# A four-layer graph network on 50000 nodes: source rows found by a link table instead of scattered back

## The chip, the cores and the metric

The kernel runs on one core of one Trainium2 chip. The metric is the device time of one execution in microseconds (us), the median of several executions. TensorE (PE) multiplies matrices, VectorE (DVE) and ScalarE (ACT) work on vectors, GpSimd (POOL) does vector work too and starts the indirect DMAs here, SyncE (SP) starts the plain DMAs.

## The reference

There are N = 50000 nodes with 128 float32 features each, and 25000 edges, already in the order of their destination. Four layers follow each other, each a layer norm, a relu, a message passing step along the edges and a residual. The first two matter here.

```python
h = jnp.maximum(_layernorm(x, axis=-1), 0.0)
x = x + _L0_gnn_ref(h, src, dst, L0_gnn_W1, L0_gnn_b1, L0_gnn_W2, L0_gnn_b2, 0)
h = jnp.maximum(_layernorm(x, axis=-1), 0.0)
x = x + _L1_gnn_ref(h, edge_index, edge_type_8, L1_gnn_W, L1_gnn_root, L1_gnn_bias, L1_gnn_gamma, L1_gnn_beta)
...
# _L0_gnn_ref: two graph convolutions with a relu between them
    loops = jnp.arange(N, dtype=src.dtype)
    s = jnp.concatenate([src, loops])
    d = jnp.concatenate([dst, loops])
    h = x @ W
    deg = jax.ops.segment_sum(jnp.ones(d.shape, dtype=x.dtype), d, num_segments=N)
    dinv = jnp.where(deg > 0, jax.lax.rsqrt(deg), jnp.zeros_like(deg))
    norm = dinv[s] * dinv[d]
    msgs = h[s] * norm[:, None]
    out = jax.ops.segment_sum(msgs, d, num_segments=N)
    return out + b
# _L1_gnn_ref: one matrix per relation, mean over the edges of a relation, batch norm, mish
    h = jnp.einsum('ni,rio->rno', x, W)
    ...
    msgs = h[edge_type, src] / counts[edge_type, dst][:, None]
    agg = jax.ops.segment_sum(msgs, dst, num_segments=N)
    out = agg + x @ root + bias
    mu = jnp.mean(out, axis=0)
    var = jnp.var(out, axis=0)
    out = (out - mu) * jax.lax.rsqrt(var + EPS) * gamma + beta
    return out * jnp.tanh(jax.nn.softplus(out))
```

The third layer (a message and an update network) and the fourth (attention by edge) are untouched by the change. `L0` is the first layer; its result with the residual is called x1 below, and the second layer's output before the batch norm is called o.

## The kernel before

The edges are cut into T = 196 tiles of 128, the nodes into 98 groups of 512. C = 128 is the width of a row, HI = 392 the number of node blocks of 128. The program is a chain of phases, and each starts when the one ahead has ended on all engines.

*The sort* (`sort_edges`, line 127) puts the edges in two orders, by destination (order 0) and by source (order 1). A histogram loop comes first. The main loop then takes one tile of edges a step and both orders in it: DVE builds masks, PE counts with them, ACT keeps a running copy, DVE picks the place of each edge (`got`), and POOL, in `put`, casts the 128 places to integers (L361), copies the two numbers that travel with each edge (L362) and scatters these 128 rows of 8 bytes into a table in DRAM (`pairs_dram`, L367). Each of these steps waits for the one ahead of it, POOL's DMA also for its own cast and copy. Two `got` buffers let DVE run ahead by one pick in each order. `edge_tables` (line 378) reads the sorted rows back and makes the index tables. A place in the sorted order is called a slot, tile t holding slots 128 t to 128 t + 127.

*The first node pass* (`nodes_first`, line 798) does what needs no edge: by groups of 512 nodes it stores four tables with one row a node, the rows h, g, x1 and o as they would be if the node had no edge coming in. SP stores them with DMAs at L842, in pieces of 2 KB, four rows each.

*Three edge passes* (`edges_first`, `edges_second`, `edges_third`: e1, e2, e3) then correct what edges change. Slots in order 0 run over edges sorted by destination, so that the edges of one destination are neighbours. A tile is gathered by source (POOL, an indirect DMA of 128 rows of 512 bytes, L1060), PE sums rows of equal destination by a mask matmul and carries the running sum over to the next tile (`sums`, L1088 and L1089, with ACT's copy `totsb` at L1095), and what follows makes the new row. The last slot of a destination has its complete sum. Only such a last slot is right, and POOL scatters its row to the row of that node in the node table (L1066, where an index past N - 1 drops the other slots). The next pass gathers its sources out of this table.

- e1 gathers h by source and x by destination, makes g and scatters it to `g1_dram`; SP stores x and g by slot too.
- e2 gathers g by source, loads x and g by slot with SP (L1319, L1321), makes x1, scatters it to `x1_dram` and stores it by slot (L1315).
- e3 gathers x1 by source, loads x1 by slot (L1443), makes o and scatters it to `o_dram`.

Each engine runs its own software pipeline over the tiles, in `Stages`: at step i, a piece of work with lag a handles tile i - a. Rings of LONG = 8 buffers and counting semaphores keep the order (`w.done`, `w.freed`, `w.landed` and `w.drained` are waits for a step done, a buffer free, a transfer in and a transfer out). POOL's step in e1 is the scatter of lag 6, then the two gathers of lag 0; in e2 the scatter of lag 6, then the gather; in e3 the scatter of lag 9, then the gather.

*The second node pass* (`nodes_second`, line 1745) reads the tables o (L1798) and x1 (L1801), again in pieces of 2 KB, finishes the second layer and does the third's node part; the later edge passes e4 to e6 do the rest.

## Time and profile before

| | |
|---|---|
| time, median of 3 executions | 6418.55 us (6417.73 to 6421.22) |
| the profiled execution's own time | 6417.43 us |
| its span in the profile | 6415.6 us |
| PE, DVE, ACT, POOL busy in the span | 71%, 66%, 39%, 67% |
| first and last table store of the first node pass | 1199.9 and 1788.1 us |
| first and last scatter of e1 | 1809.2 and 2552.4 us |
| first gather and last scatter of e2 | 2560.5 and 3075.2 us |
| first gather and last scatter of e3 | 3087.5 and 3853.9 us |
| first and last load of o in the second node pass | 3887.7 and 4569.9 us |

The span is what the profiler sees between the first and the last instruction; some 2 us of the execution lie around it. Instructions are named by their line in the kernel, so an indirect gather on L1060 stands for several passes, which differ by tile names: e_GS<-h_dram and e_XD<-in_x are e1's, e_GS<-g_dram is e2's, e_XX<-x_dram is e3's. The granted clock (PEclk) is 1.00 at 2.4 GHz and 0.50 at 1.2 GHz; a value between them is a mean over both.

### The profile page before, as it was taken

To read this page: it belongs to the slowest core of one execution; us is meant where nothing else is said; L and a number is where in the kernel's file an instruction comes from. 1 tells how busy PE (TensorE), PEld (TensorE's weight loads), DVE (VectorE), ACT (ScalarE), POOL (GpSimd) and SP (SyncE) were. 2 spreads that over 40 slices of the span, in tenths; PEclk is the share of its full clock that TensorE was granted. 3 is DMA by queue.
4 is the path that set the end of the run, shared out by engine and by line. 5 is a ranking of instruction groups with operands and counts; after the bars stand their busy time and mean duration, and the time that the engine had idled before them with its cause. 6 is when DMAs were issued, how large, how long until landed. Compare 5 with 4: busy or idle time off the path is not lost. (4 is left out here: it accounts for less than half of the span.)

```text
span 6415.6 us, 108189 instructions
## 1 busy us (share of the span) xinstructions
PE 4572.0 (71%) x22420; PEld 3273.5 (51%) x22420; DVE 4237.9 (66%) x18463; ACT 2478.7 (39%) x6573; POOL 4269.3 (67%) x5400
## 2 busy tenths in 40 slices
PE   7666664599977777788799995777777777756620
PEld 2222222477755555666566664555566666645510
DVE  8766666666644444555799995778755555589930
ACT  0122221477733333222344446888722222234410
POOL 0455556466667777777566664677678888777767
PEclk9999997799955555777899997888878888855555
DMA  0000000366622222444111114555422222122222
GB/s 6 0 0 0 0 0 5 133 218 220 214 87 81 81 81 77 119 120 121 53 47 48 48 43 137 176 174 172 146 69 67 66 66 67 59 70 76 76 78 82
DMA packets 548654, 542.30 MB, mean 85 GB/s; under 512 B 96294, under 2 KB 402578, under 8 KB 548132
## 3 DMA queue, kind: packets, MB, share of 16 engines
q1 hardware_dynamic: 447780, 361.56, 17.9%
q0 software_dynamic: 100352, 175.05, 9.8%
q8 instruction: 173, 2.83, 0.2%
q14 instruction: 349, 2.86, 0.2%
HBM read 258.86 MB, written 295.61 MB: 86 GB/s over the span
## 5 line engine op out<-in xcount | busy, mean ns | idle before, releaser
L367 POOL DMA_INDIRECT pairs_dram<-so_travels,so_place x392 | 381.7, 974 | 358.6 <-DVE so_got L251 262.9
L1095 ACT COPY e_totsb<-e_tot 128x128 f32<-128x128 f32 x980 | 256.5, 262 | 769.3 <-PE e_tot L1089 753.6
L1072 PE MATMUL e_krow<-ident,key 128*128 128x128 f32 x1960 | 514.3, 356 | 32.9 <-DVE e_totsb L1056 32.9
L1089 PE MATMUL e_tot<-e_totsb,e_carry 128*128 128x128 f32 x1960 | 522.1, 361 | 0.0
L303 PE MATMUL so_pick<-so_base,so_lo_t 128*128 128x392 f32 x784 | 385.6, 576 | 187.0 <-DVE so_got L251 184.4
L345 ACT COPY so_base<-so_run 128x392 f32<-128x392 f32 x392 | 190.2, 485 | 843.2 <-PE so_run L307 674.2
L1060 POOL DMA_INDIRECT e_XX<-out,index x392 | 386.0, 985 | 136.7 <-issue 67.9
L1079 DVE TENSOR_SCALAR e_same<-e_krow,key 128x128 f32<-128x128 f32 x980 | 335.5, 342 | 204.2 <-PE e_krow L1072 200.2
L1072 PEld LDWEIGHTS e_krow<-ident,key 128*128 128x128 f32 x1960 | 432.3, 272 | 33.8 <-DVE e_totsb L1056 33.8
L1089 PEld LDWEIGHTS e_tot<-e_totsb,e_carry 128*128 128x128 f32 x1960 | 436.8, 275 | 0.0
L1557 PE MATMUL e_rel<-w_rel,e_HT 128*128 128x512 f32 x784 | 384.9, 613 | 65.7 <-DVE e_PM L1483 65.7
L251 DVE CUSTOM_DVE_ANT_0 so_picked<-so_pick,so_one_hi 128x392 f32<-128x392 f32 x392 | 218.9, 559 | 287.8 <-POOL so_place L361 287.8
L1088 PE MATMUL e_tot<-e_MSG,e_same 128*128 128x128 f32 x784 | 247.6, 409 | 206.2 <-DVE e_MSG L2227 168.2
L1080 DVE TENSOR_SCALAR e_carry<-e_krow,key,last 128x128 f32<-128x128 f32 x980 | 393.7, 402 | 0.0
L1088 PE MATMUL e_tot<-e_GS,e_same 128*128 128x128 f32 x784 | 271.9, 445 | 150.2 <-DMA e_GS<-g_dram,index 96.6
L1066 POOL DMA_INDIRECT o_dram<-e_O,index x196 | 198.2, 1011 | 228.3 <-DVE e_O L1473 212.7
L1060 POOL DMA_INDIRECT e_XX<-x_dram,index x196 | 281.4, 1436 | 70.9 <-issue 59.2
L2024 DVE SCALAR_TENSOR_TENSOR e_YG<-e_y,e_b_mv,spread 128x128 f32<-128x128 f32 x196 | 68.8, 351 | 386.6 <-POOL e_b_rs L768 386.6
L1115 DVE BATCH_NORM_STATS2 e_ln_six<-e_XD 128x6 f32<-128x128 f32 x196 | 57.7, 294 | 375.2 <-DMA e_XD<-in_x,index 375.1
L1088 PEld LDWEIGHTS e_tot<-e_GS,e_same 128*128 128x128 f32 x784 | 177.1, 281 | 245.4 <-DMA e_GS<-g_dram,index 137.3
L1088 PEld LDWEIGHTS e_tot<-e_MSG,e_same 128*128 128x128 f32 x784 | 157.8, 252 | 264.1 <-DVE e_MSG L2227 214.4
L303 PEld LDWEIGHTS so_pick<-so_base,so_lo_t 128*128 128x128 f32 x784 | 125.6, 201 | 281.3 <-issue 188.0
(409 smaller groups left out, 15539.6 us busy)
## 6 DMA issues: line engine op xcount, KB each, us to landing
n_X<-in_x SPq DMA_DIRECT2D x97, 256.0 KB
h_dram<-n_H SPq DMA_DIRECT2D x97, 256.0 KB
x_dram<-n_X SPq DMA_DIRECT2D x97, 256.0 KB, 2.1
g_dram<-n_G SPq DMA_DIRECT2D x97, 256.0 KB, 2.5
o_dram<-n_O SPq DMA_DIRECT2D x97, 256.0 KB, 3.2
n_O<-o_dram SPq DMA_DIRECT2D x97, 256.0 KB
n_X<-x_dram SPq DMA_DIRECT2D x97, 256.0 KB
xh_dram<-n_X SPq DMA_DIRECT2D x97, 256.0 KB
```

What stands on the lines that cost most here:

```text
L251: dve.tensor_tensor_reduce(picked[:, o, :], pick_ps[o][:, 0:HI], one_hi[:, c, o, :], 1.0, 0.0, ALU.mult, ALU.add, got[:, o, :]).then_inc(p ...
L303: pe.matmul(pick_ps[o][:, 0:HI], lo_t[:, c, o, :], base[:, o, :], start=True, stop=False, skip_group_check=True)
L367: pool.indirect_dma_start(k.pairs[o], bass.IndirectOffsetOnAxis(ap=place[q][:, 0:1], axis=0), travels[q][:, :], None).then_inc(put_out[q], 16)
L1060: pool.indirect_dma_start(tile, None, table, bass.IndirectOffsetOnAxis(ap=self.k.index[:, self.o, t, which:which + 1], axis=0))\
L1066: pool.indirect_dma_start(table, bass.IndirectOffsetOnAxis(ap=self.k.index[:, self.o, t, 2:3], axis=0), tile, None, bounds_check=N - 1, oo ...
L1072: pe.matmul(banks[b % 2][:, 0:P], self.k.key[:, self.o, t + 1:t + 2].to_broadcast([P, P]), self.k.ident[:, :], start=True, stop=True).then ...
L1079: dve.tensor_scalar(self.same[b][:, :], banks[b % 2][:, 0:P], self.k.key[:, self.o, t + 1:t + 2], None, ALU.is_equal)
L1080: dve.tensor_scalar(self.carry[b][:, :], banks[b % 2][:, 0:P], self.k.key[:, self.o, t:t + 1], self.k.last[:, :], ALU.is_equal, ALU.mult). ...
L1088: pe.matmul(banks[b % 2][:, 0:C], self.same[b][:, :], rows, start=i == 0, stop=False)
L1089: pe.matmul(banks[b % 2][:, 0:C], self.carry[b][:, :], self.totsb[(b - 1) % self.L][:, :], start=False, stop=True).then_inc(self.w["tot"], 1)
L1095: act.copy(self.totsb[b][:, :], banks[b % 2][:, 0:C]).then_inc(self.w["totsb"], 1)
L1557: last = pe.matmul(rel[h][:, :], HT[b][:, 0, :], k.w_rel[:, h * 4:h * 4 + 4, :].rearrange("c r d -> c (r d)"), start=True, stop=True)
```

## The change

The source rows of the next pass are no longer brought into the node table. A link says where a node's row stands: in the node table, if no edge comes in, or else at the node's last slot in the slot table, which is appended to the node table.

- The sort makes a table `linked` with one number a node (the node itself, or N plus its last slot), five DVE operations over 392 columns. SP stores it to `linked_dram`. POOL waits for it ahead of the main loop. In the main loop POOL starts one more indirect DMA a step (`look_up`), a gather of 128 numbers of 4 bytes by the edges' sources, two steps ahead of their use, into a third column of order 0's numbers. The copy of the travelling numbers goes, and with it its two waits on POOL; the DMA reads the numbers in place, and rows of order 0 have 12 bytes. POOL's loop is unrolled. Two transposes, a copy and a cast bring the links back in sorted order (`linked_i`).
- e1 and e2 scatter nothing. e2 gathers by `linked_i` out of `g1_dram`, which now holds N node rows and the slot rows behind them. x1 and o share one table `ox_dram` of rows [o, x1] with 1 KB each. e2 stores by slot rows of [0, x1], so that the store is 128 KB a tile.
- e3 gathers rows of 1 KB from there and uses their second half. SP loads x1 by slot a second time, into the output tile, with lag 5, once the scatter of the tile that had the buffer is out. POOL's scatter writes o and x1 as one row of 1 KB, and waits for that load too.
- The first node pass stores o and x1 as halves of the rows of `ox_dram`, so in pieces of 512 bytes; the second node pass loads them so.

```diff
-        numbers = sb("numbers", [P, T, 2, 2])
+        numbers = [sb(f"numbers{o}", [P, T, 3 - o]) for o in range(2)]
         H = T // 2
-        rows_back = sb("rows_back", [H, 2, 2, P, 2])
+        rows_back = [sb(f"rows_back{o}", [H, 2, P, 3 - o]) for o in range(2)]
+        node_id_i, node_id, linked = sb("node_id_i", [P, HI], I32), sb("node_id", [P, HI]), sb("linked", [P, HI])
+        place_f, place_i = sb("place_f", [P, T]), sb("place_i", [P, T], I32)
...
+            dve.scalar_tensor_tensor(place_f[:, :], lo[:, 1, :], float(HI), hi[:, 1, :], ALU.mult, ALU.add)\
+                .then_inc(digits, 1)
+            dve.wait_ge(digits, 7)
...
+            dve.tensor_copy(place_i[:, :], place_f[:, :]).then_inc(digits, 1)
             for o in range(2):
-                dve.scalar_tensor_tensor(numbers[:, :, o, 0], node_f[:, o, :], float(R), type_f[:, :],
+                dve.scalar_tensor_tensor(numbers[o][:, :, 0], node_f[:, o, :], float(R), type_f[:, :],
                                          ALU.mult, ALU.add).then_inc(digits, 1)
-                dve.tensor_copy(numbers[:, :, o, 1], node_f[:, 1 - o, :]).then_inc(digits, 1)
+                dve.tensor_copy(numbers[o][:, :, 1], node_f[:, 1 - o, :]).then_inc(digits, 1)
...
+            dve.wait_ge(ids_ready, 1)
+            link(dve.tensor_copy(node_id[:, :], node_id_i[:, :]))
+            link(dve.scalar_tensor_tensor(linked[:, :], picked[:, 0, :], N - 1.0, node_id[:, :], ALU.add, ALU.subtract))
+            link(dve.tensor_scalar(hist[:, 1, :], hist[:, 0, :], 0.5, None, ALU.is_gt))
+            link(dve.tensor_tensor(linked[:, :], linked[:, :], hist[:, 1, :], ALU.mult))
+            dve.tensor_tensor(linked[:, :], linked[:, :], node_id[:, :], ALU.add).then_inc(linked_ready, 1)
...
+            sp.wait_ge(linked_ready, 1)
+            sp.dma_start(k.linked_at.rearrange("(p h) w -> p (h w)", h=HI), linked[:, :]).then_inc(linked_out, 16)
...
-            pool.wait_ge(digits, 13)
-
-            def put(r, first=False):
-                for c in range(2):
-                    for o in range(2):
-                        q, t = c * 2 + o, r * 2 + c
-                        n = t * 2 + o + 1
-                        pool.wait_ge(pick_read, n + 4)
-                        if not first:
-                            pool.wait_ge(put_out[q], r * 16)
-                        pool.sem_inc(turn, 1)
-                        pool.tensor_copy(place[q][:, :], got[:, o, :]).then_inc(got_free, 1)
-                        pool.tensor_copy(travels[q][:, :], numbers[:, bass.ds(t, 1), o, :].rearrange("p a w -> p (a w)"))\
-                            .then_inc(put_ready, 1)
-                        pool.wait_ge(put_ready, n)
-                        pool.wait_ge(got_free, n + 2)
-                        pool.sem_inc(turn, 1)
-                        pool.indirect_dma_start(k.pairs[o], bass.IndirectOffsetOnAxis(ap=place[q][:, 0:1], axis=0),
-                                                travels[q][:, :], None).then_inc(put_out[q], 16)
-
-            put(0, first=True)
-            with pool.Fori(1, T // 2) as r:
-                put(r)
+            pool.iota(node_id_i[:, :], pattern=[[GROUP, NG], [1, J]], base=0, channel_multiplier=J).then_inc(ids_ready, 1)
+            pool.wait_ge(digits, 15)
+            pool.wait_ge(linked_out, 16)
+
+            def look_up(t):
+                pool.indirect_dma_start(numbers[0][:, t, 2:3], None, k.linked_at,
+                                        bass.IndirectOffsetOnAxis(ap=place_i[:, t:t + 1], axis=0))\
+                    .then_inc(linked_in[t % 4], 16)
+
+            look_up(0)
+            look_up(1)
+            for t in range(T):
+                if t + 2 < T:
+                    look_up(t + 2)
+                for o in range(2):
+                    q, n = t % 2 * 2 + o, t * 2 + o + 1
+                    pool.wait_ge(pick_read, n + 4)
+                    if t >= 2:
+                        pool.wait_ge(put_out[q], t // 2 * 16)
+                    pool.tensor_copy(place[q][:, :], got[:, o, :]).then_inc(got_free, 1)
+                    pool.wait_ge(got_free, n + 2)
+                    if o == 0:
+                        pool.wait_ge(linked_in[t % 4], 16 * (t // 4 + 1))
+                    pool.indirect_dma_start(k.pairs[o], bass.IndirectOffsetOnAxis(ap=place[q][:, 0:1], axis=0),
+                                            numbers[o][:, t, :], None).then_inc(put_out[q], 16)
...
+    def gather_linked(self, pool, tile, table, t, b, move):
+
+        pool.indirect_dma_start(tile, None, table, bass.IndirectOffsetOnAxis(ap=self.k.linked_i[:, t:t + 1], axis=0))\
+            .then_inc(self.w.moves[move][b], 16)
...
-                if at := s.at(6, i, b0):
-                    t, b, n = at
-                    w.done(pool, "go", n)
-                    p.scatter(pool, k.G1, GO[b][:, :], t, b, "go_out")
...
-            s.each(pool, step, 6)
-            w.drain(pool, "go_out", T)
+            s.each(pool, step, 0)
...
-                    sp.dma_start(tile_rows(k.slot_x2, t), XO[b][:, :]).then_inc(w.moves["slot_x"][b], 16)
+                    sp.wait_ge(blank, L)
+                    sp.dma_start(tile_rows(k.OX[N:N + T * P, :], t), XO[b][:, :]).then_inc(w.moves["slot_x"][b], 16)
...
-                    p.scatter(pool, k.X1, XO[b][:, :], t, b, "xo_out")
...
-                    p.gather(pool, GS[b][:, :], k.G1, 0, t, b, "g_in")
-
-            s.each(pool, step, 6)
-            w.drain(pool, "xo_out", T)
+                    p.gather_linked(pool, GS[b][:, :], k.G1, t, b, "g_in")
...
+            for b in range(L):
+                dve.memset(XO[b][:, 0:C], 0.0).then_inc(blank, 1)
...
-                    dve.tensor_tensor(XO[b][:, :], y[b % 2][:, 0:C], XD[b][:, :], ALU.add).then_inc(w["xo"], 1)
+                    dve.tensor_tensor(XO[b][:, C:2 * C], y[b % 2][:, 0:C], XD[b][:, :], ALU.add).then_inc(w["xo"], 1)
...
-                    sp.dma_start(XX[b][:, 1, :], tile_rows(k.slot_x2, t)).then_inc(w.moves["x_in"][b], 16)
-
-            s.each(sp, step, 0)
+                    sp.dma_start(XD[b][:, :], tile_rows(k.slot_x2, t)).then_inc(w.moves["x_in"][b], 16)
+                if at := s.at(5, i, b0):
+                    t, b, n = at
+                    w.drained(sp, "o_out", b, n)
+                    sp.dma_start(OX[b][:, C:2 * C], tile_rows(k.slot_x2, t)).then_inc(w.moves["x1_in"][b], 16)
+
+            s.each(sp, step, 5)
...
-                    p.scatter(pool, k.O, O[b][:, :], t, b, "o_out")
+                    w.landed(pool, "x1_in", b, n)
+                    p.scatter(pool, k.OX[0:N, :], OX[b][:, :], t, b, "o_out")
...
-                    p.gather(pool, XX[b][:, 0, :], k.X1, 0, t, b, "g_in")
+                    p.gather_linked(pool, XS[b][:, :], k.OX, t, b, "g_in")
...
-                for lag, table, tile, size, done, move in ((9, k.O, O, 4, "o", "o_out"), (6, k.X1, X1, 4, "x1", "x1_out"),
+                for lag, table, tile, size, done, move in ((9, k.OX[:, 0:C], O, 4, "o", "o_out"), (6, k.OX[:, C:2 * C], X1, 4, "x1", "x1_out"),
...
-                    sp.dma_start(at("O", g)[0:rows], node_rows(k.O, g, rows)).then_inc(w.move("o_in", g), 16)
+                    sp.dma_start(at("O", g)[0:rows], node_rows(k.OX[:, 0:C], g, rows)).then_inc(w.move("o_in", g), 16)
...
-                    sp.dma_start(at("X1", g)[0:rows], node_rows(k.X1, g, rows)).then_inc(w.move("x1_in", g), 16)
+                    sp.dma_start(at("X1", g)[0:rows], node_rows(k.OX[:, C:2 * C], g, rows)).then_inc(w.move("x1_in", g), 16)
...
-        k.pairs = [nc.dram_tensor(f"pairs{o}_dram", (P * T, 2), F32, kind="Internal").ap() for o in range(2)]
+        k.pairs = [nc.dram_tensor(f"pairs{o}_dram", (P * T, 3 - o), F32, kind="Internal").ap() for o in range(2)]
+        k.linked_at = nc.dram_tensor("linked_dram", (P * HI, 1), F32, kind="Internal").ap()
...
+        k.G1 = nc.dram_tensor("g1_dram", (N + T * P, C), F32, kind="Internal").ap()
+        k.OX = nc.dram_tensor("ox_dram", (N + T * P, 2 * C), F32, kind="Internal").ap()
...
+        k.slot_g, k.slot_x2 = k.G1[N:N + T * P, :], k.OX[N:N + T * P, C:2 * C]
```

## Rows read from the trace of the kernel before

**Rows 1.** Busy time by stretch: sort, first node pass, e1, e2, e3, second nodes.

```profile
core 0: us, PE busy (x) PEld busy (x) DVE busy (x) ACT busy (x) POOL busy (x), PEclk, DMA share, GB/s
200.00:1060.00 860.00, 569.72 (x1931) 243.38 (x1929) 567.52 (x2313) 186.97 (x386) 503.65 (x1160) 0.94 0.01 0
1200.00:1780.00 580.00, 531.00 (x3740) 427.77 (x3741) 400.63 (x2106) 458.44 (x964) 378.36 (x668) 1.00 0.63 217
1800.00:2540.00 740.00, 584.93 (x1930) 411.63 (x1929) 345.91 (x1743) 268.62 (x965) 563.08 (x575) 0.50 0.29 81
2565.00:3065.00 500.00, 402.54 (x1926) 311.00 (x1926) 275.08 (x965) 102.28 (x386) 379.71 (x382) 0.75 0.43 120
3100.00:3840.00 740.00, 674.66 (x3448) 449.90 (x3449) 738.16 (x2884) 305.28 (x1153) 465.14 (x377) 1.00 0.16 46
3910.00:4650.00 740.00, 547.21 (x2990) 426.45 (x2991) 581.22 (x2308) 617.36 (x1053) 508.96 (x576) 0.84 0.53 167
```

**Rows 2.** Timeline of POOL in the sort (start and duration in us).

```profile
start us, us, engine line op out<-in xcount [idle before <-releaser]
600.64 0.97 POOL L367 DMA_INDIRECT pairs_dram<-so_travels,so_place  x1 [0.96 <-DVE so_got L251]
601.62 0.20 POOL L361 CAST so_place<-so_got 128x1 int32<-128x1 f32 x1
601.74 0.19 POOL L362 COPY so_travels<-so_numbers 128x2 f32 x1
602.80 0.97 POOL L367 DMA_INDIRECT pairs_dram<-so_travels,so_place  x1 [0.87 <-POOL so_travels L362]
```

**Rows 3.** Waits of DVE in the sort's main loop: total us, times, longest.

```profile
DVE so_picked L251 <- POOL so_place L361: 285.8, 197, 2.4
```

**Rows 4.** Timeline of POOL in e1.

```profile
2120.04 0.94 POOL L1060 DMA_INDIRECT e_XD<-in_x,index  x1 [0.30 <-ACT e_GO L1272]
...
2123.89 0.94 POOL L1060 DMA_INDIRECT e_XD<-in_x,index  x1 [0.31 <-ACT e_GO L1272]
```

**Rows 5.** Timeline of POOL in e2.

```profile
2699.67 1.01 POOL L1066 DMA_INDIRECT x_dram<-e_XO,index  x1 [0.30 <-issue]
...
2702.27 1.01 POOL L1066 DMA_INDIRECT x_dram<-e_XO,index  x1 [0.30 <-issue]
```

**Rows 6.** Groups of POOL instructions: busy us, mean ns, idle before, releasers.

```profile
L367 POOL DMA_INDIRECT pairs_dram<-so_travels,so_place x392 | 381.7, 974 | 358.6 <-DVE so_got L251 262.9 <-POOL so_travels L362 85.1 <-issue 10.6
...
L1060 POOL DMA_INDIRECT e_XX<-x_dram,index x196 | 281.4, 1436 | 70.9 <-issue 59.2 <-SPq L671 11.4 <-ACT e_H L1592 0.3
```

**Rows 7.** Timeline of PE, and of ACT, at the head of e1.

```profile
1805.44 0.77 PE L1088 MATMUL e_tot<-e_GS,e_same 128*128 128x128 f32 x2 [0.21 <-issue]
...
1808.74 0.55 PE L1088 MATMUL e_tot<-e_GS,e_same 128*128 128x128 f32 x1 [0.21 <-issue]
...
1806.73 0.27 ACT L1095 COPY e_totsb<-e_tot 128x128 f32<-128x128 f32 x1 [0.81 <-PE e_tot L1089]
```

**Rows 8.** Busy time in short stretches of e1 and e2.

```profile
1802.00:1825.00 23.00, 20.13 (x67) 14.35 (x67) 11.91 (x64) 8.64 (x32) 16.25 (x18) 0.50 0.27 74
2574.00:2578.00 4.00, 3.75 (x26) 2.82 (x24) 3.16 (x12) 1.23 (x5) 3.09 (x4) 1.00 0.50 133
2606.00:2611.50 5.50, 5.50 (x24) 4.76 (x25) 3.00 (x10) 1.06 (x4) 4.28 (x5) 0.50 0.31 85
```

**Rows 9.** Timeline of PE at two places in e2.

```profile
2575.34 0.46 PE L1088 MATMUL e_tot<-e_GS,e_same 128*128 128x128 f32 x2
...
2577.05 0.46 PE L1088 MATMUL e_tot<-e_GS,e_same 128*128 128x128 f32 x2
...
2608.41 0.63 PE L1088 MATMUL e_tot<-e_GS,e_same 128*128 128x128 f32 x2
...
2610.84 0.42 PE L1088 MATMUL e_tot<-e_GS,e_same 128*128 128x128 f32 x1
```

**Rows 10.** Timeline of SP in e2.

```profile
2700.31 0.43 SPq L1319 DMA_DIRECT2D e_XD<-slot_x_dram  x1
```

**Rows 11.** Timeline of POOL at the end of e2.

```profile
3087.55 0.99 POOL L1060 DMA_INDIRECT e_XX<-x_dram,index  x1 [11.39 <-SPq L671]
```

**Rows 12.** Timeline of POOL in e3.

```profile
3402.68 1.01 POOL L1066 DMA_INDIRECT o_dram<-e_O,index  x1 [1.03 <-DVE e_O L1473]
```

More of the change, by code:

```diff
@@ L146, in sort_edges @@
         place = [sb(f"place{q}", [P, 1], I32) for q in range(4)]
-        travels = [sb(f"travels{q}", [P, 2]) for q in range(4)]
         one_lo = sb("one_lo", [P, 2, 2, P], BF16)
@@ L267, in _ @@
                     link(dve.tensor_copy(k.sorted[:, o, w, :], row_ps[o][:, w * T:(w + 1) * T]))
+            link(dve.tensor_copy(k.linked[:, :], pick_ps[0][:, 0:T]))
         @block.tensor
@@ L324, in _ @@
                         at = w * T + half * H
-                        last = pe.transpose(row_ps[o][:, at:at + H], rows_back[:, o, half, :, w], k.ident[0:H, 0:H])
+                        pe.transpose(row_ps[o][:, at:at + H], rows_back[o][:, half, :, w], k.ident[0:H, 0:H])
+            for half in range(2):
+                last = pe.transpose(pick_ps[0][:, half * H:(half + 1) * H], rows_back[0][:, half, :, 2], k.ident[0:H, 0:H])
             last.then_inc(turned_back, 1)
@@ L460, in _ @@
                 link(dve.tensor_copy(k.index[:, o, :, o], idx[:, o, :]))
+            link(dve.tensor_copy(k.linked_i[:, :], k.linked[:, :]))
             dve.wait_ge(flat_in, 16)
@@ L1109, in __init__, with stats @@
         self.ve, self.iv, self.rs = (sb(n, [P, S]) for n in ("ve", "iv", "rs"))
-    def stats(self, dve, X, b, n):
+    def stats(self, dve, rows, b, n):
         self.w.freed(dve, self.name + "_mv", n)
         for s in range(self.S):
-            last = dve.bn_stats(self.six[b][:, s, :], X[:, s, :])
+            last = dve.bn_stats(self.six[b][:, s, :], rows[s])
         last.then_inc(self.w[self.name + "_six"], 1)
@@ L1269, in step @@
                     w.done(act, "y", n)
-                    w.drained(act, "go_out", b, n)
                     w.drained(act, "slot_g", b, n)
@@ L1335, in step @@
                     w.freed(pool, "tot", n)
-                    p.gather(pool, GS[b][:, :], k.G1, 0, t, b, "g_in")
-            s.each(pool, step, 6)
-            w.drain(pool, "xo_out", T)
+                    p.gather_linked(pool, GS[b][:, :], k.G1, t, b, "g_in")
+            s.each(pool, step, 0)
         @block.vector
@@ L1539, in step @@
                     w.done(pe, "osq", n)
-                    for c, src in enumerate((O, OSQ)):
-                        last = pe.matmul(stat[:, c:c + 1], src[b][:, :], k.is_last[:, t:t + 1], start=False, stop=True,
+                    for c, src in enumerate((OX[b][:, 0:C], OSQ[b][:, :])):
+                        last = pe.matmul(stat[:, c:c + 1], src, k.is_last[:, t:t + 1], start=False, stop=True,
                                          skip_group_check=True)
@@ L1576, in step @@
                     w.freed(act, "st", n)
[L1577 removed]
+                    act.activation(OSQ[b][:, :], OX[b][:, 0:C], ACT.Square).then_inc(w["osq"], 1)
                 if at := s.at(8, i, b0):
@@ L2348, in program @@
         table = lambda name: nc.dram_tensor(name, (N, C), F32, kind="Internal").ap()
-        k.H0, k.G1, k.X1, k.O = (table(n) for n in ("h0_dram", "g1_dram", "x1_dram", "o_dram"))
+        k.H0 = table("h0_dram")
+        k.G1 = nc.dram_tensor("g1_dram", (N + T * P, C), F32, kind="Internal").ap()
+        k.OX = nc.dram_tensor("ox_dram", (N + T * P, 2 * C), F32, kind="Internal").ap()
         k.XH = nc.dram_tensor("xh_dram", (N, 2 * C), F32, kind="Internal").ap()
         slots = lambda name: nc.dram_tensor(name, (T * P, C), F32, kind="Internal").ap()
-        k.slot_x, k.slot_g, k.slot_x2 = (slots(n) for n in ("slot_x_dram", "slot_g_dram", "slot_x2_dram"))
+        k.slot_x = slots("slot_x_dram")
+        k.slot_g, k.slot_x2 = k.G1[N:N + T * P, :], k.OX[N:N + T * P, C:2 * C]
         constants(nc, k)
```

44 lines of the change are left out of this document (22 added, 22 removed).

## Prediction

> **What bounds the kernel now.** I read the windows of the five stages that the change touches first, one row a stage, to see which engine is busy and at what clock, and then for each stage a few microseconds of the timeline of the engine that looked full. The busy share alone misleads here, because an indirect DMA's gap counts as idle.
>
> In the sort's main loop POOL is busy for 503.65 of 860 us [rows 1], which looks loose, but its timeline has no slack: a pick's DMA ends, its successor's cast starts at once, and the next DMA starts 0.87 us after the copy, so a pick takes 602.80 − 600.64 = 2.16 us [rows 2]. Three POOL instructions a pick and two picks a step make 1160 / 6 = 193.3 steps in 860 us, 4.45 us each [rows 1]; two picks are 4.32 of it. DVE waits 285.8 us for POOL's cast [rows 3]. So POOL sets the pace.
>
> In the first edge pass (e1) three indirect DMAs follow each other on POOL, each about 0.94 to 1.01 us with a gap of 0.30; the same gather comes back 2123.89 − 2120.04 = 3.85 us later [rows 4]. Ten matmuls a tile give 1930 / 10 tiles in 740 us, 3.83 us a tile, with TensorE at half of its clock (0.50, that is 1.2 GHz) throughout [rows 1]. In the second pass (e2) two such DMAs alternate, 2702.27 − 2699.67 = 2.60 us a tile [rows 5]; 1926 / 10 tiles in 500 us give the same, at a mean clock of 0.75 [rows 1]. Both are POOL's. In the third pass (e3) DVE is busy 738.16 of 740 us [rows 1]. The two node passes have no such single engine, and the DMA engines are at 0.63 and 0.53 [rows 1].
>
> **The change part by part.** *Sort.* Out goes the copy of the travelling numbers, with two waits on POOL itself. In comes one look-up per step, an indirect gather of 128 single numbers, and an unrolled loop. A pick becomes a cast (0.20), the release of the DMA's wait, and the DMA (0.97). The nearest row for the release is the 0.87 after the copy [rows 2], on the same engine; then a pick is 2.04 us and two are 4.08. At the other end the 0.87 counts from the cast's start, 0.20 less each, and two are 3.68 (the sum 78 us lower). The look-up stands behind the other order's DMA and waits for nothing that is late, so it costs the gap 0.30 between two indirect DMAs that are not waited for [rows 4] and 0.97 [rows 6]: 1.27. No row shows a gather of 4-byte pieces. The row of 8-byte pieces that are scattered has 974 ns [rows 6], the rows of 512-byte pieces 0.94 to 0.98 [rows 4, 5], so the size hardly shows and I take 0.97; the upper bound is the 1436 ns of e3's gather [rows 6], and a gain is excluded, since it is an added instruction on the engine that sets the pace. The sum is 4.08 + 1.27 = 5.35 us a step, against 4.45: 0.90 x 196 = +176 us. What queues behind the look-up on POOL is the cast, and DVE waits for that; DVE and PE have 4.45 us a step of which they use 567.52 / 193.3 = 2.9 and 569.72 / 193.3 = 2.9 [rows 1], so they follow. The o = 0 DMA also waits for the look-up of two steps earlier, some 10 us before, which hides its landing; without that cover the landing would stand in every step. Before the loop come the link table's five DVE operations, its store and two look-ups (2.5), behind it two transposes, a copy and a cast; I estimate 5 us together, between 2.5 and 10. Sort: **+181**.
>
> *e1.* Out goes the scatter to G1 and its wait for GO. POOL then needs 2 x 1.27 = 2.54 us a tile. What is late next can be read at the head of the stage, where gathers ran ahead: the sums of one tile start at 1805.44, those of the next at 1808.74, 3.30 us on [rows 7]. Inside it lies a loop over three engines: sums and carry sum on PE until ACT's copy at 1806.73, ACT's root, DVE's scaling and masks, then the next sums. PE was busy 20.13 of 23.00 us there and the clock stayed at 0.50 [rows 8], so I keep 3.30: (3.83 − 3.30) x 195 = −103. The last scatter's drain goes too, some 2 us by estimate. SP's store of the slots stays and waits as before. e1: **−105**.
>
> *e2.* Out goes the scatter to X1; POOL needs 1.28 a tile for the gather, whose index alone differs. What is late next is PE's own ten matmuls: at full clock (1.00, 2.4 GHz) sums come 2577.05 − 2575.34 = 1.71 us apart, at half clock 2610.84 − 2608.41 = 2.43 [rows 9]. In the first of these stretches PE was busy 3.75 of 4.00 us and kept its clock [rows 8]; the second had no gap, at the lower clock [rows 8]. With gathers no longer late PE should have few gaps, so I take the full clock, 1.75 on average with a slower start: (2.60 − 1.75) x 195 = −166. SP issues three transfers of 0.43 us or less a tile [rows 10], under 1.4 with gaps. Five 64 KB transfers a tile stay five by bytes, as the slot store doubles while the scatter goes; their DMA share of 0.43 [rows 1] rises to 0.43 x 2.60 / 1.75 = 0.64, which the first node pass sustains [rows 1]. The eight memsets run once, beside the first loads. At the end POOL drained its last scatter: the next gather came 11.39 us after it [rows 11], of which I take 4 back. e2: **−170**; bounds −176 at 1.71 and −37 at 2.43.
>
> *e3 and the node passes.* e3 gathers rows twice as wide, scatters one 1 KB row instead of 512 B, and SP loads x1 once more. POOL has an idle 1.03 us in each tile, waiting for e_O [rows 12], that covers wider rows; uncovered, 0.1 a tile would be 20 us. The extra load waits for the scatter of eight tiles before, four steps earlier (15 us), and the scatter has it four steps after its issue; SP's next load queues behind that wait and DVE's statistics behind that load, and both have those steps of slack. DVE's instructions are the same, so 0. In the node passes two tables move as 512-byte pieces. e2's traffic of such pieces runs at 120 / 0.43 = 279 GB/s for a full share, the first node pass at 217 / 0.63 = 344 [rows 1]; with two of its five transfers at the slower rate its share rises from 0.63 to 0.69, the second pass's by about as little. Engines in both wait for other engines, not for a full DMA: 0, with a bound of +34 and +25 if all of it stood open (0.06 x 580, 0.034 x 740).
>
> **Sum.** 181 − 105 − 170 = −94 against the profiled execution's 6417.4 us gives 6323; that execution lies 1 us under the median, so **6325**.
>
> **The rivals.** *A: e1's clock rises.* With gathers always ahead PE has fewer gaps than now. The sums and carry sum take 1.29 us of the loop at half clock [rows 7]; a full clock would save about 0.5 of it (an estimate from e2, whose ten matmuls shrink by 0.72): 98 us, 6227. Against it: the first 23 us had just this pace, and the clock stayed at 0.50 [rows 8]. The Trainium skill ("TensorE: Matmul & The Clock Gate", Part 1: The HAM clock gate) says that the slow clock is the default and activity releases it; by that rule the shorter gaps work for this rival, and the rows at e1's start do not bear it out so far.
>
> *B: e2's clock doesn't hold.* If e2 has the mix of now, half of its time at each clock, the tile is (1.71 + 2.43) / 2 = 2.07: 63 us less gained, 6388. For it: the stage runs at 0.75 today. Against it: the lower clock comes now after waits for gathers.
>
> *C: the look-up is dear.* If a gather of single numbers pays its own dispatch (0.87 instead of 0.30) and e3's 1.44, each costs 2.31: +204 us, 6529, slower. It decides from a step of 5.89 us on (+0.54 over mine). Against it: DMAs on POOL that wait for nothing show a gap of 0.30 everywhere [rows 4, 5].
>
> *D: the look-up is stretched* to 1.44 beside DVE's masks, the mean of e3's gather [rows 6]: +91, 6416. Against it: the scatters between the same masks take 974 ns [rows 6]. The Trainium skill ("SBUF — State Buffer", SBUF: two separate sides) says that some DVE operations lock GpSimd out of a shared port, so that it can't write descriptors. By that rule this rival would come true; the sort's own scatters do not show it.
>
> *E: the passes have another bound*, and e1 and e2 gain nothing: 6325 + 275 = 6600. The short stretches at a faster pace speak against it [rows 7, 9].
>
> **How the numbers follow.** Forecast 0.60, A 0.10, B 0.14, C 0.05, D 0.08, E 0.03. The forecast's own range is 6290 to 6350. Down to 6220 takes in A, up to 6405 takes in B and the node passes' bounds: 0.84 in all. A measurement of this kernel tells some 0.2% (13 us) from no change; the forecast, A and B are faster by more (0.84), D is within (0.08), C and E are slower (0.08).
>
> **What would show it.** Right: a sort step of 5.2 to 5.4 us with the look-up near 0.97; e1 at 3.3 a tile, clock 0.50, DVE no longer waiting for x; e2 at 1.7 to 1.8 with its clock near 1.00; e3 and the node passes as long as before. Wrong: a look-up over 1.5, e2 at a clock under 0.9, a node pass longer by over 20 us, or e1 at a clock above 0.50.

## The result and the profile after

The changed kernel takes 6087.47 us (median of four, 6084.19 to 6091.28) against 6419.89 us of four executions of the kernel before, run beside it: a ratio of 0.948, 95% interval 0.947 to 0.950. The forecast was 6325 us, so the direction was right and the gain was 3.5 times the one forecast; the time lies below the range.

Where it went, from the starts of each part in the two traces (the sort with the index tables ends where the node pass's first statistics start, the passes start with POOL's first gather):

| part | before, us | after, us | difference | forecast |
|---|---|---|---|---|
| sort and tables, to the first statistics | 1184.4 | 1142.7 | −41.7 | +181 |
| first node pass | 608.1 | 610.2 | +2.1 | 0 |
| e1 | 768.0 | 660.9 | −107.1 | −105 |
| e2 | 527.0 | 349.2 | −177.8 | −170 |
| e3 and row tables | 814.1 | 815.7 | +1.6 | 0 |
| second node pass | 760.0 | 759.8 | −0.2 | 0 |
| e4 to e6 | 1754.0 | 1747.1 | −6.9 | not touched |

The differences add up to −330.0 us, which is that of the two spans (6085.6 and 6415.6). One row carries the miss: the sort was forecast to become longer and became shorter. The windows of the changed kernel, stretch by stretch as in [rows 1] (sort, first nodes, e1, e2, e3, second nodes):

```profile
core 0: us, PE busy (x) PEld busy (x) DVE busy (x) ACT busy (x) POOL busy (x), PEclk, DMA share, GB/s
200.00:1010.00 810.00, 563.85 (x1921) 240.93 (x1919) 604.15 (x2300) 186.07 (x384) 639.71 (x956) 0.94 0.02 1
1150.00:1730.00 580.00, 530.27 (x3707) 425.83 (x3708) 402.47 (x2115) 455.49 (x955) 376.19 (x668) 0.99 0.68 216
1765.00:2395.00 630.00, 578.27 (x1905) 407.13 (x1906) 324.63 (x1715) 265.30 (x952) 360.61 (x383) 0.50 0.30 80
2420.00:2750.00 330.00, 306.08 (x1907) 230.89 (x1907) 258.02 (x953) 101.00 (x381) 180.09 (x191) 0.99 0.66 191
2780.00:3520.00 740.00, 676.16 (x3459) 451.17 (x3459) 738.32 (x2880) 305.00 (x1151) 466.03 (x379) 1.00 0.31 91
3590.00:4330.00 740.00, 545.74 (x2994) 424.92 (x2992) 580.70 (x2312) 614.35 (x1049) 509.72 (x578) 0.84 0.55 166
```

POOL runs five instructions in a sort step now: 956 / 5 = 191 steps in 810 us are 4.24 us each, less than before in spite of a third DMA. In e1 1905 / 10 tiles in 630 us are 3.31 us, at the same clock of 0.50; in e2 1907 / 10 in 330 us are 1.73 us, at 0.99. The DMA share of the first node pass is 0.68, where 0.69 was worked out.

The timeline of POOL in the sort, beside [rows 2]:

```profile
600.02 0.99 POOL L392 DMA_INDIRECT pairs_dram<-so_numbers,so_place  x1 [0.28 <-POOL so_place L388]
601.01 0.20 POOL L388 CAST so_place<-so_got 128x1 int32<-128x1 f32 x1
601.49 0.98 POOL L392 DMA_INDIRECT pairs_dram<-so_numbers,so_place  x1 [0.28 <-POOL so_place L388]
602.77 0.99 POOL L374 DMA_INDIRECT so_numbers<-linked_dram,so_place_i  x1 [0.31 <-issue]
603.77 0.20 POOL L388 CAST so_place<-so_got 128x1 int32<-128x1 f32 x1
604.24 0.99 POOL L392 DMA_INDIRECT pairs_dram<-so_numbers,so_place  x1 [0.28 <-POOL so_place L388]
```

A step is two picks and a look-up, 604.24 − 600.02 = 4.22 us. The look-up costs 602.77 + 0.99 − (601.49 + 0.98) = 1.29. A pick is 601.49 − 600.02 = 1.47: its cast starts at once, as before, but the DMA follows 0.28 us after the cast, not 0.87. The groups of POOL say that this holds for all of them:

```profile
L392 POOL DMA_INDIRECT pairs_dram<-so_numbers,so_place x392 | 385.9, 984 | 109.1 <-POOL so_place L388 109.1
...
L374 POOL DMA_INDIRECT so_numbers<-linked_dram,so_place_i x196 | 193.7, 988 | 235.3 <-DMA linked_dram<-so_linked 172.1 <-issue 63.1
```

392 picks have 109.1 us of idle time ahead of their DMA, 0.28 each; before it was 358.6 us [rows 6]. The look-up's 988 ns is close to the 974 to 984 of the scatters beside it.

In e1 the loop that was read at its head [rows 7] runs through the whole pass. PE waits 0.21 us in each tile, 2105.86 − 2102.57 = 3.29 us:

```profile
2102.57 0.77 PE L1115 MATMUL e_tot<-e_GS,e_same 128*128 128x128 f32 x2 [0.21 <-issue]
...
2105.86 0.76 PE L1115 MATMUL e_tot<-e_GS,e_same 128*128 128x128 f32 x2 [0.21 <-issue]
```

### The profile page after: what moved, and what is told of

It is laid out like the page before. It is cut to its first block and busy times, and to the rows that moved or that the text cites. A ratio compares the mean times of both kernels' runs of the same rounds, so it can differ in the third digit from the quotient of the medians.

```text
span 6085.6 us, 105588 instructions
## 1 busy us (share of the span) xinstructions
PE 4481.8 (74%) x22422; PEld 3198.6 (53%) x22422; DVE 4250.0 (70%) x18480; ACT 2478.5 (41%) x6573; POOL 4002.6 (66%) x4813
## 3 DMA queue, kind: packets, MB, share of 16 engines
q14 instruction: 359, 2.93, 0.2%
## 5 line engine op out<-in xcount | busy, mean ns | idle before, releaser
L1116 PE MATMUL e_tot<-e_totsb,e_carry 128*128 128x128 f32 x1960 | 497.8, 347 | 0.0
L392 POOL DMA_INDIRECT pairs_dram<-so_numbers,so_place x392 | 385.9, 984 | 109.1 <-POOL so_place L388 109.1
L1099 PEld LDWEIGHTS e_krow<-ident,key 128*128 128x128 f32 x1960 | 410.0, 259 | 29.6 <-DVE e_totsb L1078 29.6
L1116 PEld LDWEIGHTS e_tot<-e_totsb,e_carry 128*128 128x128 f32 x1960 | 412.9, 261 | 0.0
L1093 POOL DMA_INDIRECT ox_dram<-e_OX,index x196 | 198.2, 1011 | 228.7 <-DVE e_OX L1498 215.5
L374 POOL DMA_INDIRECT so_numbers<-linked_dram,so_place_i x196 | 193.7, 988 | 235.3 <-DMA linked_dram<-so_linked 172.1
L1088 POOL DMA_INDIRECT e_XS<-ox_dram,linked_i x196 | 281.2, 1435 | 78.8 <-issue 59.1
L1082 POOL DMA_INDIRECT e_XD<-in_x,index x196 | 184.7, 942 | 200.3 <-ACT e_HD L1303 185.5
L1088 POOL DMA_INDIRECT e_GS<-g_dram,linked_i x196 | 184.8, 943 | 176.1 <-PE e_tot L1116 142.2
L1115 PE MATMUL e_tot<-e_GS,e_same 128*128 128x128 f32 x784 | 241.8, 401 | 77.6 <-issue 47.6
```

Of the source, the lines that this page charges most:

```text
L392: pool.indirect_dma_start(k.pairs[o], bass.IndirectOffsetOnAxis(ap=place[q][:, 0:1], axis=0), numbers[o][:, t, :], None).then_inc(put_out[ ...
L1082: pool.indirect_dma_start(tile, None, table, bass.IndirectOffsetOnAxis(ap=self.k.index[:, self.o, t, which:which + 1], axis=0))\
L1088: pool.indirect_dma_start(tile, None, table, bass.IndirectOffsetOnAxis(ap=self.k.linked_i[:, t:t + 1], axis=0))\
L1093: pool.indirect_dma_start(table, bass.IndirectOffsetOnAxis(ap=self.k.index[:, self.o, t, 2:3], axis=0), tile, None, bounds_check=N - 1, oo ...
L1099: pe.matmul(banks[b % 2][:, 0:P], self.k.key[:, self.o, t + 1:t + 2].to_broadcast([P, P]), self.k.ident[:, :], start=True, stop=True).then ...
L1115: pe.matmul(banks[b % 2][:, 0:C], self.same[b][:, :], rows, start=i == 0, stop=False)
```

## The experiments

The questions: why did the idle time ahead of a pick's DMA fall to 0.28 us, when the cast's release is still waited for; are e1 and e2 explained by their scatters; what holds e1's clock at 0.50; and what do the look-ups cost?

**1. The increment put back.** The old loop had an increment of a semaphore `turn` between a pick's waits and its DMA. The trace also keeps POOL's semaphore instructions, which the views leave out. In the changed kernel the DMA itself carries the wait for its cast, in all 392 picks; with the increment between, that wait sits in an instruction of its own, together with the increment.

```diff
...
                     if o == 0:
                         pool.wait_ge(linked_in[t % 4], 16 * (t // 4 + 1))
+                    pool.sem_inc(turn, 1)
                     pool.indirect_dma_start(k.pairs[o], ...
```

> The changed kernel, with the semaphore increment that the kernel before had between the waits of a pick and its DMA put back, in both orders; nothing else. Theory (a DMA whose wait stands in an instruction of its own, ahead of it, is dispatched only once that wait has ended, and the dispatch is what the 0.87 us were; a DMA that carries its wait itself is dispatched meanwhile): the idle time between a cast and its DMA goes from 0.28 to 0.75 to 0.87 us, a sort step from 4.22 to 5.2 to 5.4 us, the time from 6087 to 6280 to 6315 us. Rival 1 (the registers of the loop cost the time) and rival 2 (it was the copy's release): the idle time stays at 0.28 us and the time at 6087 us.

Measured: 6302.44 us. POOL's timeline in the sort:

```profile
600.14 0.19 POOL L388 CAST so_place<-so_got 128x1 int32<-128x1 f32 x1
601.13 0.98 POOL L393 DMA_INDIRECT pairs_dram<-so_numbers,so_place  x1 [0.79 <-POOL so_place L388]
...
604.44 0.99 POOL L393 DMA_INDIRECT pairs_dram<-so_numbers,so_place  x1 [0.83 <-POOL so_place L388]
```

The idle time is back at 0.79 to 0.83 us; 946 instructions in a window of 1010 us make a step of 5.34 us. That is near the step of 5.35 that the prediction had worked out, and one increment, with the wait that it takes off the DMA, makes the difference: +215 us. The instruction itself takes 17 to 43 ns; the DMA starts 0.75 us (median) after its end. No copy is in this loop, so it is not the copy's release, and there is no loop register.

**2. The old loop unrolled, the increments kept.**

```diff
...
-            with pool.Fori(1, T // 2) as r:
+            for r in range(1, T // 2):
                 put(r)
```

> The kernel before with POOL's sort loop unrolled, so that no register is in its waits; the copy, its waits and the semaphore increment between the waits and the DMA stay. Theory (the DMA is dispatched behind a wait of its own): the idle time ahead of a DMA stays near 0.87 us, a step at 4.3 to 4.45 us, the time within 6390 to 6422 us. Rival 1 (the loop's registers): the idle time falls to 0.3 us, a step to 3.2 to 3.9 us, the time to 6175 to 6310 us. Rival 2 (the copy's release): as the theory.

Measured: 6399.88 us, a gain of 22 us. POOL's timeline in the sort:

```profile
600.73 0.19 POOL L362 COPY so_travels<-so_numbers 128x2 f32<-128x2 f32 x1
601.74 1.02 POOL L367 DMA_INDIRECT pairs_dram<-so_travels,so_place  x1 [0.82 <-DVE so_got L251]
```

The idle time is 0.82 instead of 0.87 us: registers and branches cost little of it.

**3. The old loop unrolled, without the increments.** The diff of 2, and

```diff
-                        pool.sem_inc(turn, 1)
                         pool.tensor_copy(place[q][:, :], got[:, o, :]).then_inc(got_free, 1)
...
                         pool.wait_ge(got_free, n + 2)
-                        pool.sem_inc(turn, 1)
```

> The kernel before with POOL's sort loop unrolled, and without the two semaphore increments between waits and what follows them; the copy and its waits stay, and the DMA carries the last wait. Theory: the idle time ahead of a DMA falls to about 0.3 us, two picks to 2 x (0.20 + 0.12 + 0.28 + 0.97) = 3.1 us, a step to 3.1 to 3.5 us as DVE comes next, the time to 6160 to 6235 us. Rival 1 (the loop's registers): the same time as the unrolled kernel with the increments. Rival 2 (the copy's release): the idle time stays at 0.87 us, the time within 6390 to 6422 us.

Measured: 6330.41 us, a miss: the theory gave 6160 to 6235, and the gain of 91 us is less than half of that.

The group of its scatters:

```profile
L365 POOL DMA_INDIRECT pairs_dram<-so_travels,so_place x392 | 381.7, 974 | 248.5 <-POOL so_travels L361 238.6 <-issue 9.9
```

The idle time is 248.5 / 392 = 0.63 us. The DMA waits for two things here, its cast and its copy. In the trace it carries the wait for the copy; the wait for the cast stands ahead of it in an instruction of its own, now without an increment. From the end of that instruction to the DMA it is 0.71 us (median of 392), where it is 0.74 in the kernel before and in run 2. So the delay is nearly the same; the idle time is less because the copy ends after that instruction. The next run takes the copy and its wait away.

**4. The changed put alone.** The diffs of 2 and 3, and the numbers read in place:

```diff
-                        pool.tensor_copy(travels[q][:, :], ...).then_inc(put_ready, 1)
-                        pool.wait_ge(put_ready, n)
...
-                                                travels[q][:, :], None).then_inc(put_out[q], 16)
+                                                numbers[:, t, o, :], None).then_inc(put_out[q], 16)
```

> The kernel before with the sort's put alone as in the changed kernel: unrolled, no copy of the travelling numbers, no semaphore increments, the DMA carrying the wait for its cast; no links, no look-ups, all scatters stay. Theory (the changed put alone is worth what the look-ups then take): a step falls from 4.45 to 2.95 us, as with the look-ups ahead of the loop, and the time to 6420 - 196 x 1.5 = 6125 us, within 6110 to 6150. Rival (the put gains only beside a look-up, whose DMA hides the next dispatch): a step stays at 3.4 us or more, 6210 us or more.

Measured: 6123.62 us, ratio 0.954 (0.951 to 0.956).

The group of its scatters, and the window of the sort:

```profile
L362 POOL DMA_INDIRECT pairs_dram<-so_numbers,so_place x392 | 383.5, 978 | 114.6 <-POOL so_place L360 108.5 <-issue 6.1
```

```profile
200.00:750.00 550.00, 469.95 (x1878) 232.10 (x1877) 545.45 (x2251) 182.60 (x376) 439.48 (x748) 1.00 0.02 1
```

The idle time is 0.29 us, a step 550 / (748 / 4) = 2.94, and DVE is busy 545.45 of 550 us: the time of POOL's two picks and that of DVE's work have become equal. So a gain of 297 us, beside the 332 of the whole change, could be had without any link.

**5. The look-ups ahead of the loop.**

```diff
-            look_up(0)
-            look_up(1)
             for t in range(T):
-                if t + 2 < T:
-                    look_up(t + 2)
+                look_up(t)
+            for q in range(4):
+                pool.wait_ge(linked_in[q], 16 * (T // 4))
+            for t in range(T):
```

> The changed kernel with all 196 look-ups ahead of the sort's main loop instead of one in each step. Theory (POOL bounds the step, and a look-up costs it 1.29 us): 196 look-ups take 253 us ahead of the loop, a step falls from 4.22 to 2.95 (POOL's two picks) to 3.4 us (if DVE's 3.15 us of work a step come next), and the time is 6087 + 251 - 0.8 to 1.27 x 196 = 6090 to 6180 us. Rival (the look-ups lie beside something else that sets the step): the step stays near 4.2 us and the time is about 6335 us.

Measured: 6080.12 us, 10 us under the range. The look-ups run from 193.1 to 439.3 us, 1.26 each, and the loop's 196 steps end at 1015.4, 2.94 each. So a look-up adds 1.28 to a step that would have 2.94 without it; it hides behind nothing. The group of the look-ups:

```profile
L374 POOL DMA_INDIRECT so_numbers<-linked_dram,so_place_i x196 | 185.2, 945 | 231.3 <-DMA linked_dram<-so_linked 171.9 <-issue 59.4
```

Here, with DVE idle beside it, one takes 945 ns; in the changed kernel's loop it takes 988.

**6. The scatters of e1 and e2 put back.**

```diff
...
+                if at := s.at(6, i, b0):
+                    t, b, n = at
+                    w.done(pool, "go", n)
+                    p.scatter(pool, k.G1, GO[b][:, :], t, b, "go_out")
...
+                    w.done(pool, "xo", n)
+                    p.scatter(pool, k.X1, XO[b][:, C:2 * C], t, b, "xo_out")
...
```

> The changed kernel with the scatters of e1 (into the node rows of G1) and of e2 (into a table of their own, that nobody reads) put back, with their waits. Theory (POOL's indirect DMAs set the pace of both passes): e1 goes back from 3.31 to 3.83 us a tile, +103 to +107 us, e2 from 1.73 to 2.60 us with its clock back at 0.7 to 0.8, +165 to +178 us; the time is 6355 to 6372 us. Rival (the gain of e2 comes from the links or the wide store, not from the scatter): e2 stays under 2 us a tile and the time is about 6195 us.

Measured: 6377.39 us, 5 us over the range. Windows of e1 and e2:

```profile
1765.00:2480.00 715.00, 567.04 (x1870) 399.12 (x1869) 333.09 (x1678) 260.10 (x934) 544.09 (x556) 0.50 0.29 81
2530.00:3010.00 480.00, 388.07 (x1856) 298.38 (x1855) 264.23 (x928) 98.43 (x372) 365.99 (x367) 0.75 0.50 145
```

e1 is at 715 / 187.0 = 3.82 us a tile again, e2 at 480 / 185.6 = 2.59 with its clock at 0.75. From first gather to first gather they take 768.0 and 528.0 us, where the kernel before has 768.0 and 527.0. The scatters, with their waits, are the whole of what these passes gained.

**7. TensorE's gap in e1 filled,** with FILL = 2 matmuls that nobody reads, and then (8) with FILL = 6.

```diff
                     w.landed(pe, "g_in", b, n)
+                    for f in range(FILL):
+                        pe.matmul(tot[b % 2][:, 256:256 + P], k.ident_b[:, :], k.ident_b[:, :], start=True, stop=True)
                     p.sums(pe, tot, [GS[b][:, :]], b, n)
```

> The changed kernel with two matmuls of 128 columns in bf16, whose result nobody reads, ahead of each tile's sums in e1, where TensorE waits 0.21 us for the masks. Rival A of the prediction in its sharper form (that gap alone keeps e1 at 1.2 GHz): the granted clock of e1 goes from 0.50 to 0.9 or more, a tile from 3.31 to about 2.8 us, the time to 5985 to 6000 us. Theory of the prediction (e1 stays at 0.50 in any case): the clock stays at 0.50, a tile at 3.3 to 3.45 us, the time at 6085 to 6115 us.

> The changed kernel with six unread bf16 matmuls of 128 columns ahead of each tile's sums in e1, so that TensorE has work of its own for longer than any wait. If a clock without gaps rises (rival A): granted clock 0.9 or more in e1, a tile at 2.8 to 2.9 us, 5990 to 6010 us. If e1 stays at half clock whatever TensorE does: 3.07 + 6 x 0.107 = 3.7 us a tile, about 6165 us.

Measured: 6085.74 us with two, 5986.93 us with six, 3 us under its range. Windows of e1, the first with two, the second with six:

```profile
1765.00:2395.00 630.00, 618.71 (x2301) 443.18 (x2301) 326.07 (x1722) 267.32 (x959) 360.32 (x382) 0.50 0.30 81
```

```profile
1765.00:2295.00 530.00, 411.06 (x3050) 308.06 (x3051) 325.05 (x1716) 265.30 (x952) 365.48 (x383) 1.00 0.36 96
```

With two, TensorE is busy 618.71 of 630 us, its clock stays at 0.50 and a tile takes 630 / (2301 / 12) = 3.29 us. With six, the clock is at 1.00 and a tile takes 530 / (3050 / 16) = 2.78 us, though TensorE is busy only 411.06 of 530 us: more work, 101 us less time.

**9. DVE's masks first in e1.**

```diff
+                if now:
+                    t, b, n = now
+                    p.masks(dve, krow, t, b, n)
                 if mid:
                     t, b, n = mid
                     w.done(dve, "ln_rs", n)
...
                     ln.inverse(dve, b, n)
-                    p.masks(dve, krow, t, b, n)
```

> The changed kernel with DVE's two mask operations of e1 ahead of the scaling that waits for ScalarE's root, instead of behind it. Theory (e1's 3.31 us are the loop sums, copy, root, scaling, masks, sums, and only the order of DVE's queue closes it): TensorE has no gap left, 3.07 us a tile at half clock; if the clock then rises, POOL's two gathers bound the tile at 2.55 to 2.8 us. The time is 6040 us at half clock, 5940 to 5990 us at full clock. Rival (e1 is bound by something else, as the gathers or their landing): a tile stays at 3.3 us, the time at 6087 us.

Measured: 6081.39 us, a miss. PE waits for e_A now, which had moved behind the masks (timeline of PE):

```profile
2101.28 0.47 PE L1277 MATMUL e_aT<-ident,e_A 128*128 128x128 f32 x1 [0.58 <-DVE e_A L1253]
```

**10. e_A and the masks first.** The diff of 9, with the block that makes e_A (`if ends:`) in front of the masks.

> The changed kernel with DVE's order in e1 turned: the sum of a tile's gathered rows and its own (e_A) and the masks stand ahead of the scaling that waits for ScalarE's root. With the masks alone in front, TensorE waited 0.58 us a tile for e_A in place of 0.21 for the masks. Theory (DVE's order alone closes e1's loop): no gap is left on TensorE, 3.07 us a tile at half clock and 6040 us; at full clock, if it comes, POOL's 2.55 to 2.8 us a tile and 5940 to 5990 us. Rival (another order on ScalarE closes the same loop): 3.2 to 3.3 us a tile, 6065 to 6087 us.

Measured: 5932.14 us, ratio 0.924 (0.921 to 0.927), 8 us under the range at full clock. Window of e1:

```profile
1765.00:2245.00 480.00, 402.84 (x1926) 305.48 (x1924) 346.78 (x1728) 263.85 (x962) 361.49 (x383) 0.80 0.40 106
```

480 / (1926 / 10) = 2.49 us a tile at a mean clock of 0.80: POOL's two gathers set the pace, 2 x (0.94 + 0.30). The order of three DVE instructions was worth 155 us. At half clock TensorE's own work is 578.27 / 190.5 = 3.04 us a tile, so by estimate about a third of it is the loop that was opened (3.31 to 3.04) and the rest came with the clock, which goes back and forth between its two levels here.

**11. The look-ups moved** behind the sort, into the first node pass and e1. The sort stores the link table as integers and sorts two numbers a row again; the index tables make `place_i` from the sorted sources.

```diff
...
+def look_up(k, pool, g, half, links):
...
+    pool.indirect_dma_start(out, None, k.linked_at, bass.IndirectOffsetOnAxis(ap=place, axis=0)).then_inc(links, 16)
...
+                if at := s.at(N1LAG, i, b0):
+                    g, b, n, rows = at
+                    look_up(k, pool, g, 0, links)
...
                     p.gather(pool, XD[b][:, 0, :], k.x, 1, t, b, "x_in")
+                    if b % 2:
+                        look_up(k, pool, t, None, links)
```

> The changed kernel with the look-ups taken out of the sort: the link table is stored as integers, and once the edges are sorted, the links are looked up straight into e2's index table, 98 look-ups in the first node pass (one a group) and 98 in e1 (behind every second tile's gathers). Theory (a look-up costs only where POOL sets the pace): a sort step falls from 4.22 to 2.95 us, -249 us; POOL has 3.3 us of e1's 3.31 free for 2.54 + 0.64 and about 2 us a group free in the node pass, so nothing is given back there: 5835 to 5860 us. Rival (POOL's small steps in the node pass lie on the path, and a look-up delays them): up to 1.27 us a group, 5960 us.

Measured: 5946.63 us: the theory's 5835 to 5860 is missed, and the rival's 5960 is near. From first to first the node pass takes 712 us (610 before), e1 661 as it did. Windows of sort, node pass and e1:

```profile
200.00:750.00 550.00, 469.91 (x1875) 232.13 (x1876) 545.76 (x2253) 182.05 (x375) 440.62 (x750) 1.00 0.02 1
900.00:1590.00 690.00, 558.27 (x3794) 442.49 (x3794) 432.43 (x2136) 473.96 (x976) 485.17 (x776) 0.98 0.59 184
1620.00:2240.00 620.00, 568.62 (x1873) 399.83 (x1873) 320.31 (x1692) 261.35 (x937) 452.06 (x478) 0.50 0.31 81
```

The waits of PE in the node pass (total us, times, longest), in the changed kernel and then in this run:

```profile
PE n_stat_ps L964 <- POOL n_HM L921: 46.9, 46, 1.6
```

```profile
PE n_stat_ps L972 <- POOL n_HM L925: 116.9, 85, 2.7
```

A step of the sort is at 2.93 us. In e1, where POOL had room, 98 look-ups cost nothing. In the node pass, where POOL was busy 376 of 580 us, they cost 1.04 us each: PE waits longer for n_HM, which stands behind them in POOL's queue, 70 of the 102 us that the pass grew by.

**12. Both,** the order of 10 and the look-ups of 11, with e1's half of them in e2.

```diff
...
+                    if b % 2:
+                        look_up(k, pool, t, None, w.moves["l_in"][b])
+                if at := s.at(AHEAD, i, b0):
+                    t, b, n = at
                     w.freed(pool, "tot", n)
+                    if b % 2:
+                        w.landed(pool, "l_in", b, n)
                     p.gather_linked(pool, GS[b][:, :], k.G1, t, b, "g_in")
```

> The changed kernel with DVE's order in e1 turned (as in the reordered kernel, 5932 us) and with the look-ups out of the sort: one a group in the first node pass (98), the other 98 in e2, each four tiles ahead of the gather that needs it. Theory (a look-up costs what POOL's queue lacks where it stands): the sort gives 249 us back, the node pass takes 102 us as measured before, e2 goes from 1.73 to POOL's 1.27 + 0.64 = 1.91 us a tile, +35 us: 5820 us. If e2's clock falls once TensorE waits for gathers again: 2.1 to 2.3 us a tile, 5860 to 5895 us. Rival (e2's links come too late to its gathers): over 2.5 us a tile, above 5930 us.

Measured: 5817.56 us, near the 5820 expected, ratio 0.906 (0.905 to 0.908). The window of e2:

```profile
2120.00:2480.00 360.00, 313.03 (x1905) 235.80 (x1904) 263.37 (x952) 101.02 (x381) 264.51 (x279) 0.97 0.61 174
```

360 / (1905 / 10) = 1.89 us a tile, POOL's queue, and the clock stays at 0.97. This is the fastest version of the study, 270 us under the changed kernel.

## Why the prediction was wrong

**The sort is the step that failed,** and in it one term: "The nearest row for the release is the 0.87 after the copy". A pick was put at 0.20 + 0.87 + 0.97 = 2.04 us and measured 1.47; the end taken as the lower bound, 1.84, was too high as well. The row was read as the latency of a release. Most of it is a delay of the DMA behind the instruction that held the wait for its cast. Run 1 shows it: the same cast, release and DMA take 0.28 or 0.8 us, depending on one empty increment between them, and with the increment the step is 5.34 us, near the prediction's 5.35.

The traces bear it out in seven kernels. Where the wait for the cast stands in an instruction of its own (the kernel before, runs 1, 2 and 3), the DMA starts 0.71 to 0.75 us (medians) after that instruction; where the DMA carries that wait (the changed kernel, runs 4 and 5), it starts 0.28 us after the cast. In run 3 no increment is left, so the increment is not needed for it. Nor does every separate wait cost it: in the changed kernel the waits for an earlier scatter and for the look-up stand in instructions of their own ahead of the DMA too, but they are met 1.7 to 3 us earlier, and no DMA is late for them. What counts is the wait that is met last. It is natural to call the delay the DMA's dispatch; what POOL does in it, no run shows.

The trace had the hint: DMAs whose waits were long met stood 0.30 us apart [rows 4, 5], and 0.87 was out of line with them. The diff had it too: a pick loses its copy, the wait for the copy and both increments of `turn`, while the wait for the cast stays. The prediction names the copy and two waits, and not the increments.

The miss in numbers: the two picks are 4.08 − 2.94 = 1.14 us a step shorter, 196 x 1.14 = 223 us. From 6325 that leads to 6102; e1, e2 and e4 to e6 make up most of the other 15. The direction of the whole was right through e1 and e2; the sort's own was forecast the wrong way.

**The look-up** was right: 1.27 predicted, 1.29 measured, nothing hides it (runs 4, 5). So a dear look-up (rival C) and one stretched to 1.44 us (rival D) are out: it takes 988 ns beside DVE's masks, and 945 where DVE is idle (run 5). By the Trainium skill ("SBUF — State Buffer", SBUF: two separate sides), some DVE operations keep GpSimd from writing descriptors. The trace shows 43 ns at most that could come from it, a tenth of rival D's stretch.

**e1** was right, −105 against −107, for the reason given: the loop over DVE's queue at half clock (run 10 opens it). *Rival A*, the full clock, did not come in the changed kernel. Its price is near what run 8 shows: at a clock of 1.00 a tile takes 2.78 us, against the rival's 2.80, though with six matmuls more in it. The Trainium skill ("TensorE: Matmul & The Clock Gate", Part 1) has the slow clock as the default that activity releases. Run 8 agrees, where added matmuls raised it; but 578.27 busy of 630 us in the changed kernel and 618.71 in run 7 left it at 0.50, and 402.84 of 480 in run 10 came with a mean of 0.80. What decides the level stays open.

**e2** was right: 1.73 us a tile against 1.75, the clock at 0.99, so that rival B is out; the ends gave a few us more than the 4 taken. The bound of −176 at 1.71 us a tile is −178 by its own terms, 0.89 x 195 + 4. Rival E is out: both passes became shorter, by what their scatters cost (run 6).

**e3 and the node passes** were right at +1.6, +2.1 and −0.2 us against 0: wider rows, a second load and the 512-byte pieces stayed under their cover.

**e4 to e6** are 6.9 us shorter with the same code. It lies in the fifth pass, whose gathers run 505.8 us against 513.8; in runs 6, 11 and 12 they run 512 with the same code. Why was not tried, and stays open.

## What to carry to other kernels

Before an idle gap ahead of a DMA is costed as latency, look at what stands between the wait and the DMA in its queue: on POOL the wait that is met last costs some 0.5 us a DMA here if it stands in an instruction of its own, as an increment behind it makes it do, and not if the DMA carries it. A DMA moved to another stage costs what that stage's queue lacks, which its busy share doesn't tell: 1.29 us in the sort, nothing in e1 and 1.04 in a node pass where POOL was busy for two thirds of the time. And where a loop through several engines holds a pass, look at the order in one engine's queue first: in run 10 it was worth 155 us, as TensorE's clock rose with it, from 0.50 to a mean of 0.80.

## What was not expected of the hardware

An empty semaphore increment between the last wait and an indirect DMA on POOL costs 0.5 us per DMA (6302.44 against 6087.47 us, 392 DMAs, 0.55 us each), though the instruction itself takes 17 to 43 ns: it takes the wait off the DMA. Six unread matmuls a tile made e1 101 us shorter, as its clock went from 0.50 to 1.00, where two left it at 0.50.
